# Transposes moved from the matrix engine to the DMA in a two-layer transformer kernel, with the second phase reordered

## The diff under test

All transposes of phase 2 and of its weights become DMA transposes (`turn`, 128 rows x 1024 columns, 256 KB each), issued from SyncE. The ternary weights of the second layer are turned from SBUF to SBUF. The second attention's weights are cast to bf16 in DRAM by GpSimd during phase 1 and turned when phase 3 loads them; the normalized rows are stored unturned and turned when phases 3 and 4 load them. FF1 weights come as 512 KB loads, four in the ring. The weights' absolute sums move to the tiles of FF2 (blocks 0 to 3), the ternary rounding is split between FF1 and FF2 (blocks 4 to 7), and the layer norm follows each tile instead of the next block's FF1. Buffers that outlive the phases hold early loads: FF1 weights and rows for phase 2, first key weights and rows for phase 3. The ring of softmax tiles grows from 6 to 8.

```diff
...
     K.s_w1t = [nc.dram_tensor(f"s_w1t{i}", [32, P, D], BF16) for i in (0, 1)]
     K.s_w2t = [nc.dram_tensor(f"s_w2t{i}", [32, P, D], BF16) for i in (0, 1)]
-    K.s_wT = {k: nc.dram_tensor("s_" + k + "T", [8, P, D], BF16) for k in ATTN1}
+    K.s_wb = {k: nc.dram_tensor("s_" + k + "b", [8, P, D], BF16) for k in ATTN1}
...
+        K.r16 = so.enter_context(nc.sbuf_tensor("r16", [P, 8 * D], BF16))
+        K.xnB = [so.enter_context(nc.sbuf_tensor(f"xnB{i}", [P, 4 * D], BF16)) for i in (0, 1)]
+        K.xk = K.xnB
+        phase1(K)
+        end_phase(K)
+        phase2(K)
...
+def turn(K, dst, src, done):
+    K.nc.sync.dma_start_transpose(dst.rearrange("p (j r) -> p j r", j=8), src).then_inc(done, 16)
...
-def prep_tern(K, L, m, off):
+def prep_tern(K, L, m, t, free):
     ve, S, v = K.ve, K.S, K.nc.vector
     s, val = K.wl_val[(L, 64 + m)]
     c = 0 if m < 32 else 1
-    t = K.tern[(off + m) % 2]
     ve.wait_ge(S.wl[s], val)
-    if ("w", L, off + m - 2) in K.T1.at:
-        ve.wait_ge(S.t1, K.T1.at[("w", L, off + m - 2)] + 1)
+    ve.wait_ge(*free)
...
+        if 8 <= n < 40:
+            k = n - 8
+            g.dma_start(K.s_wb[ATTN1[k // 8]].ap()[k % 8],
+                        K.W[ATTN1[k // 8]].ap()[(k % 8) * P:(k % 8 + 1) * P, :]).then_inc(S.wb, 16)
...
+        sp.wait_ge(S.stg[i], 16 * R1)
+    p2_load_xb(K, 0)
+    for L in range(R1):
+        p2_load_w1(K, L)
...
-def p2_prep_items(n, ft):
-    if n < 4 and ft % 4 == 1:
-        return 8 * n + ft // 4
-    if 4 <= n < 8 and ft % 2 == 1:
-        return 32 + 16 * (n - 4) + ft // 2
+def p2_tern_items(n, ft):
+    if 4 <= n < NF and ft % 4 == 1:
+        return 16 * (n - 4) + ft // 4
     return None
+def p2_late_items(n, tt):
+    return [16 * (n - 4) + 8 + 2 * tt + i for i in (0, 1)] if n >= 4 else []
+def p2_w1(K, L):
+    return K.r16[:, (L % R1) * 2 * D:(L % R1 + 1) * 2 * D]
...
 def p2_pe(K):
     pe, S, t = K.pe, K.S, K.nc.tensor
-    for n in range(NF + 1):
+    for n in range(NF):
         for ft in range(32):
             h = 32 * n + ft
-            if n < NF:
-                pe.wait_ge(S.w1_ld[h % R1], 16 * (h // R1 + 1))
-                pe.wait_ge(S.xb_ld[n % 2], 16 * (n // 2 + 1))
-                pe.wait_ge(S.a_g, h - 1)
-                xb = by_tile(K.xnB[n % 2], 4)
-                o = bank(K, h % 2).rearrange("p (a b) -> p a b", a=4)
-                for j in range(8):
-                    mm = t.matmul(o, K.w1r[h % R1][:, j * P:(j + 1) * P], xb[:, :, j, :],
-                                  start=j == 0, stop=j == 7)
-                mm.then_inc(S.p_f1, 1)
-            if n >= 1 and ft >= 6 and ft % 6 < 2 and ft < 26:
-                tl = 4 * (n - 1) + ft // 6 - 1
-                if ft % 6 == 0:
-                    k = K.T0.fill(("q", tl))
-                    pe.wait_ge(S.t0e, k)
-                    pe.wait_ge(S.v_q, tl + 1)
-                    ps = t16(K, 6, BF16)
-                    for j in range(8):
...
-        p2_gp_store(K, 30 + i)
-    p2_gp_store(K, 94)
-    p2_gp_store(K, 95)
+        if i >= 4:
+            p2_gp_store(K, i - 4)
...
+def p2_gp_store(K, m):
+    dst = K.s_w1t[1].ap()[m] if m < 32 else K.s_w2t[1].ap()[m - 32]
+    K.gp.wait_ge(K.S.trn[m % 2], 16 * (m // 2 + 1))
+    K.nc.gpsimd.dma_start(dst, K.stage[m % 2][:]).then_inc(K.S.stg[m % 2], 16)
...
+                p2_se_std(K, 4 * n - 1)
+            if n >= 1 and ft == 5:
+                p2_se_norm(K, 4 * n - 1)
+        for tt in range(4):
+            u = 4 * n + tt
+            if n < 4:
+                for i in range(4):
+                    prep_abs(K, 1, 4 * u + i)
+            if tt < 3 or n == NF - 1:
+                p2_se_std(K, u)
+                p2_se_norm(K, u)
...
+            m = p2_tern_items(n, ft)
+            if m is not None:
+                p2_ve_tern(K, m)
+            if n >= 1 and ft == 4:
+                p2_ve_norm(K, 4 * n - 1)
...
+            v.bn_aggr(mv[:, tt, :], K.bn2[:, tt * 12:(tt + 1) * 12]).then_inc(S.v_mv, 1)
+            for m in p2_late_items(n, tt):
+                p2_ve_tern(K, m)
+            if tt < 3 or n == NF - 1:
+                p2_ve_norm(K, u)
+def p2_ve_tern(K, m):
+    read = (K.S.trn[(m - NTS) % 2], 16 * ((m - NTS) // 2 + 1)) if m >= NTS else (K.S.trn[0], 0)
+    prep_tern(K, 1, m, K.tern[m % NTS], read)
...
+def p2_ve_norm(K, tl):
+    ve, S, v = K.ve, K.S, K.nc.vector
+    i = tl % 4
+    rs = K.rs2[:, i:i + 1]
+    ve.wait_ge(S.a_sd, tl + 1)
...
+def p2_load_w1(K, L):
+    K.sp.wait_ge(K.S.p_f1, 2 * (L - R1 + 1))
+    f = 2 * L % 32
+    K.nc.sync.dma_start(p2_w1(K, L).rearrange("p (t c) -> p t c", t=2),
+                        K.s_w1t[0].ap()[f:f + 2].rearrange("t p c -> p t c")
+                        ).then_inc(K.S.w1_ld[L % R1], 16)
...
+            m = p2_tern_items(n, ft)
+            if m is not None and m % 16 >= 1:
+                p2_sp_turn(K, m - 1)
+        if n == NF - 1:
+            p2_sp_ahead(K)
         for tt in range(4):
             u = 4 * n + tt
+            for m in p2_late_items(n, tt):
+                p2_sp_turn(K, m - 1)
             sp.wait_ge(S.v_acc, u + 1)
             s.dma_start(K.s_x1.ap()[u], K.xr[tt][:]).then_inc(S.x1_st[tt], 16)
+            if tt >= 1:
+                p2_sp_out(K, u - 1)
+        if n >= 4:
+            p2_sp_turn(K, 16 * (n - 4) + 15)
+    p2_sp_out(K, NT - 1)
...
+def p2_sp_out(K, u):
+    sp, S, s = K.sp, K.S, K.nc.sync
+    sp.wait_ge(S.v_q, u + 1)
+    s.dma_start(K.s_q1.ap()[u], K.qst[u % 2][:]).then_inc(S.q_st[u % 2], 16)
+    sp.wait_ge(S.a_x1, u + 1)
+    s.dma_start(K.s_xn1.ap()[u], K.xst[u % 2][:]).then_inc(S.xs_st[u % 2], 16)
+def p2_sp_turn(K, m):
+    sp, S = K.sp, K.S
+    sp.wait_ge(S.p_tern, 64 + m + 1)
+    sp.wait_ge(S.stg[m % 2], 512 + 16 * (m // 2))
+    turn(K, K.stage[m % 2][:], K.tern[m % NTS][:], S.trn[m % 2])
+def p2_sp_ahead(K):
+    sp, S = K.sp, K.S
+    sp.wait_ge(S.p_f1, 32 * NF)
+    for b in (0, 1):
+        p3_load_x(K, 0, b)
+    p3_load_wk(K)
...
-NP = 6
+NP = 8
...
     def load_w(dst, key, done, i0, i1):
-        s.dma_start(dst[:, i0 * D:i1 * D].rearrange("p (i c) -> p i c", i=i1 - i0),
-                    K.s_wT[key].ap()[i0:i1].rearrange("i p c -> p i c")).then_inc(done, 16)
+        for i in range(i0, i1):
+            turn(K, dst[:, i * D:(i + 1) * D], K.s_wb[key].ap()[i], done)
     if bi == 0:
         s.dma_start(K.xsr[:], K.W["L1_attn_xsa_scale"].ap().rearrange("(o f) -> o f", o=1)
                     ).then_inc(S.nx_ld, 16)
-        load_x(0)
-    load_w(K.wkT, "L1_attn_Wk", S.wk_ld[0], 0, 2)
+    else:
+        p3_load_wk(K)
     load_w(K.wvT, "L1_attn_Wv", S.wv_ld[0], 0, 4)
     load_w(K.wvT, "L1_attn_Wv", S.wv_ld[1], 4, 8)
-    for i in range(1, 4):
-        load_w(K.wkT, "L1_attn_Wk", S.wk_ld[i], 2 * i, 2 * i + 2)
-    load_x(1)
     if bi == 0:
         load_w(K.wqT, "L1_attn_Wq", S.wq_ld, 0, 8)
         load_w(K.woT, "L1_attn_Wo", S.wo1_ld, 0, 8)
+    else:
+        load_x(1)
...
+def p3_load_x(K, bi, ld):
+    for i in range(4):
+        turn(K, K.xk[ld % 2][:, i * D:(i + 1) * D], K.s_xn1.ap()[16 * bi + 4 * (ld % 4) + i],
+             K.S.xk_ld[ld % 2])
+def p3_load_wk(K):
+    for i in range(8):
+        turn(K, K.r16[:, i * D:(i + 1) * D], K.s_wb["L1_attn_Wk"].ap()[i], K.S.wk_ld[i // 2])
...
-        s.dma_start(K.q1[it % 3][:], K.s_q1.ap()[it]).then_inc(S.q1_ld[it % 3], 16)
+        turn(K, K.q1[it % 3][:], K.s_q1.ap()[it], S.q1_ld[it % 3])
...
```

More of the change, by code:

```diff
@@ L175, in emit_all @@
     S.wl = [sem(f"wn_ld{i}") for i in range(3)]
-    S.tl = [sem(f"tern_ld{i}") for i in range(2)]
+    S.wb = sem("attn1_cast")
     S.stg = [sem(f"stage_st{i}") for i in range(2)]
+    S.trn = [sem(f"tern_turned{i}") for i in range(2)]
     S.p_abs = sem("prep_abs")
@@ L206, in emit_all @@
         q.wait_ge(S.c_rdy, 1)
[L208 to L216, removed]
+    S.w1_ld = [sem(f"w1_ld{i}") for i in range(R1)]
+    S.xb_ld = [sem(f"xb_ld{i}") for i in (0, 1)]
+    S.xk_ld = [sem(f"xk_ld{i}") for i in (0, 1)]
+    S.wk_ld = [sem(f"wk_ld{i}") for i in range(4)]
+    S.p_f1 = sem("ff1_done")
+    with ExitStack() as so:
+        K.r16 = so.enter_context(nc.sbuf_tensor("r16", [P, 8 * D], BF16))
[4 more added lines that the diff above has]
+        phase2(K)
+        end_phase(K)
+        with ExitStack() as sk:
+            phase3_shared(K, sk)
+            for bi in (0, 1):
+                phase3(K, bi)
+                end_phase(K)
     phase4(K)
@@ L238, in t16, with spread_pe @@
     return K.ps[:, b * 512:(b + 1) * 512].bitcast(dt)
-def spread_row(K, dst, row, n, b0, loaded, done):
+def spread_pe(K, row, n, b0, loaded, done):
     K.pe.wait_ge(loaded, 16)
@@ L247, in spread_row, with spread_ve @@
     mm.then_inc(done, 1)
+def spread_ve(K, dst, n, b0, done):
     K.ve.wait_ge(done, 1)
     K.nc.vector.tensor_copy(dst, bank(K, b0, n // 512))
+def spread_row(K, dst, row, n, b0, loaded, done):
+    spread_pe(K, row, n, b0, loaded, done)
+    spread_ve(K, dst, n, b0, done)
+def turn(K, dst, src, done):
```

(117 more changed lines are left out.)

145 lines of the change are left out of this document (31 added, 114 removed).

## The computation

```
xn = layernorm(x)
x  = x + GLA(xn; Wq,Wk,Wv,Wg,bg,Wo) + ffn0(xn)      # gated linear attention, 16 heads of 64
xn = layernorm(x)
x  = x + attn1(xn; Wq,Wk,Wv,Wo,xsa_scale) + ffn1(xn)  # softmax attention over 2048 keys
ffn0(x) = gelu(x @ T(W1).T + b1) @ T(W2).T + b2       # 1024 -> 4096 -> 1024
T(W)    = clip(round(W / mean|W|), -1, 1)             # ternary weights
ffn1    : as ffn0, weights times mean|W|, inputs rounded to 8 bits by the row's maximum
```

## Baseline

| what | us |
|---|---|
| time, median of 3 (lowest to highest) | 4774.39 (4752.05 to 4817.44) |
| the profiled execution's own time / span of its slowest core | 4750.37 / 4749.3 |
| PE busy / DVE / ACT (whole span) | 4159.9 / 2329.6 / 2265.0 |
| phase 2, first FF1 matmul to last FF2 matmul | 883 to 2208 |
| phase 3, first projection | 2251 |
| phase 4, first FF1 matmul | 3789 |

### One profiled run, no edit

The page is one execution under the profiler, slowest core; times in us unless marked ns, Lnnn a source line. Parts: engine busy times, 40 slices in busy tenths (PEclk is TensorE's granted clock), DMA queues, the critical chain, the costliest instruction groups (busy, mean ns, idle before and its releaser), DMA issues.

```text
span 4749.3 us, 75420 instructions; the slowest of 8 cores (4697.4 to 4749.3 us)
## 1 busy us (share of the span) xinstructions
PE 4159.9 (88%) x27950; PEld 2054.1 (43%) x27950; DVE 2329.6 (49%) x3225; ACT 2265.0 (48%) x2843; POOL 272.5 (6%) x457
## 2 busy tenths in 40 slices
PE   2888888588798898887999899999989899999999
PEld 2777777233343344343422232432322244444444
DVE  1666887111211543442734444644444476666665
ACT  2675655223422432231289899269989422222221
POOL 0001122101100110110000000000000000000000
PEclk9999999699999999998999999999999899999999
DMA  8444554847645754661200101210110421111111
GB/s 157 141 147 143 178 161 138 223 145 219 207 132 167 240 169 143 194 206 66 95 18 14 37 28 50 91 34 4 29 37 28 143 104 45 45 45 45 45 45 36
DMA packets 202507, 497.95 MB, mean 105 GB/s; under 512 B 24869, under 2 KB 24997, under 8 KB 202151
## 3 DMA queue, kind: packets, MB, share of 16 engines
q1 hardware_dynamic: 142680, 298.07, 19.6%
q0 software_dynamic: 59472, 195.06, 14.5%
HBM read 386.10 MB, written 125.83 MB: 108 GB/s over the span
## 4 chain that ended last, share of the span: by engine, by line
PE 75%; DMA 10%; DVE 5%; DVEq 4%; issue 3%; ACT 2%; another core or an unknown queue 1%; ACTq 0%; SPq 0%; POOL 0%; POOLq 0%
PE ps L1683 9%; PE ps L1713 9%; PE ps L954 9%; PE ps L1311 7%; PE ps L482 7%; PE ps L1298 7%; DMA w1r<-s_w1t 6%; PE ps L908 5%; PE ps L1315 5%; PE ps L1270 3%; PE ps L1259 2%; PE ps L947 2%; DMA wnb<-L_ffn_W 2%; PE ps L1389 2%; PE ps L1350 2%
## 5 line engine op out<-in xcount | busy, mean ns | idle before, releaser
L1436 ACT ACTIVATE Pr<-ps,shc 128x1024 bf16<-128x1024 f32 x1024 | 1089.1, 1121 | 103.2 <-PE ps L1298 100.9
L908 PE MATMUL ps<-xnB,w1r 128*128 128x512 bf16 x2048 | 507.7, 401 | 144.5 <-DMA w1r<-s_w1t 131.6
L1001 ACT ACTIVATE hT<-ps,b1c 128x512 bf16<-128x512 f32 x256 | 175.5, 687 | 799.7 <-PE ps L908 799.4
L1729 ACT ACTIVATE h<-z 128x512 bf16<-128x512 f32 x256 | 161.3, 630 | 703.0 <-DVE z L1752 703.0
L1311 PE MATMUL ps<-Pr,vk 128*64 128x512 bf16 x2048 | 418.2, 404 | 69.5 <-DVEq L1517 69.1
L1683 PE MATMUL ps<-u,q 128*128 128x512 bf16 x2048 | 467.6, 382 | 10.4 <-DVE z L1752 5.5
L1713 PE MATMUL ps<-u,q 128*128 128x512 bf16 x2048 | 447.2, 379 | 0.0
L954 PE MATMUL ps<-w2t,hT 128*128 128x512 bf16 x2048 | 447.2, 379 | 0.0
L1298 PE MATMUL ps<-qT,kT 64*128 64x512 bf16 x2048 | 401.2, 387 | 12.8 <-ACT Pr L1436 2.5
L1315 PE MATMUL ps<-Pr,onesb 128*64 128x512 bf16 x2048 | 395.5, 381 | 0.0
L908 PEld LDWEIGHTS ps<-xnB,w1r 128*128 128x128 bf16 x2048 | 200.3, 102 | 392.6 <-issue 207.3
(11 more groups left out here) (188 smaller groups left out, 5743.8 us busy)
## 6 DMA issues: line engine op xcount, KB each, us to landing
wna<-L_ffn_W POOLq DMA_DIRECT2D x128, 512.0 KB, 4.7
w1r<-s_w1t SPq DMA_DIRECT2D x256, 256.0 KB, 7.3
wnb<-L_ffn_W POOLq DMA_DIRECT2D x128, 512.0 KB, 8.1
xt<-x_in SPq DMA_DIRECT2D x16, 1024.0 KB, 8.8
xr<-x_in SPq DMA_DIRECT2D x32, 512.0 KB, 9.9
s_x<-xr SPq DMA_DIRECT2D x32, 512.0 KB, 2.6
xk<-s_xn SPq DMA_DIRECT2D x16, 1024.0 KB, 5.5
x<-s_x SPq DMA_DIRECT2D x32, 512.0 KB, 3.3
```

The costliest lines, as they stand in the source:

```text
L908: mm = t.matmul(o, K.w1r[h % R1][:, j * P:(j + 1) * P], xb[:, :, j, :], start=j == 0, stop=j == 7)
L1436: a.activation(K.Pr[i % NP][:], bank(K, 2 * (i % 2), 2), AF.Exp, bias=K.shc[:], scale=0.125).then_inc(S.a_ex, 1)
```

## Timing with the edit

The kernel after takes 4569.02 us, the kernel before 4795.91 us (medians of four runs each).

The account below looks back on a forecast made before the run. TensorE, by what it waits for, was taken to set the end in phase 2; 230 us there, 30 at entry and 25 at exit won, 35 given back: 4774 - 285 + 35, about 4525 us, range 4400 to 4690.

Parts of the forecast that it names:

- the larger ring: Phase 2, FF1 weights: four 512 KB loads cover twice about 7 us against 7.3 us to land; most of 144.5 us wait goes.
- 15 us for the casts: Phase 1: the casts crowd its DMA and give back about 15 us.
- TensorE's time for the turns: Phase 2: turns of weights and quantized rows take TensorE 60.7 and 21.8 us; the change takes all turns off it.
- 320 us of waits and turns: Phase 2: of 1325 us, matmuls without waits need about 1006; some 320 us are waits and transposes.
- 230 us for the blocks: Phase 2's blocks: 230 of the 320 us of waits and transposes are won.
- near a plain load: Price of one DMA turn, for which no profile row existed: taken as near a plain load's.
- 30 us at the entry: Seam into phase 2: the first load of attention weights holds TensorE 30 us; 30 us are won.
- 25 at the exit: Seam from the last FF2 matmul to the key weights' landing, about 43 us: 25 us are won.
- 20 us for phase 3's turned loads: Phase 3: attention loads, now 256 KB turns in SyncE's one queue, delay the projections by about 20 us.
- The rival: Turns do not overlap, 7.3 us or more each, delaying attentions and FF1's weights: near 4840 us; slower by over 2% 0.11.

## Afterwards

### Why the prediction was right, and where its steps were not

The forecast was faster by some 250 us, to 4525 us in a range of 4400 to 4690; measured were 4569 us, a ratio of 0.958. Direction and range held. The gain of 182 us between the two profiles came for the most part from where the prediction sought it, phase 2. But the larger ring, which was to take most of the weight wait away, carried little of it by itself. The gains of the blocks and of the seams were put too high, by some 75 us, and a cost that did not come, 15 us for the casts, made up for a part of that.

**The main cause.** In FF1 of phase 2 before, TensorE's one order carried the turns of weights whose tiles came by DMA, and nearly all of the phase's DMA traffic stood there: 26 MB in the 97 us of block 1's FF1, with the DMA engines 0.89 busy, and 0.14 in FF2. The change takes the turns out of that order and much of the traffic out of FF1 (14 MB in 55.8 us), and blocks 1 to 3 run at 126.3 us each, where TensorE waits for next to nothing; 117.9 us of the 181.8 come from these three blocks. Of these 117.9 us, 73 are waits of TensorE that ended. The other 45 are busy time: 19 the matmuls of the turns, by the experiment that put them back, and by subtraction some 26 the same matmuls at a higher granted clock (FF1 stood at 0.88 to 0.93 before, 1.00 after). The prediction has no term for the clock.

Single parts were tried. The second attention's weights alone taken out of phase 2 (turns, loads and stores) shortened the three blocks by 48 us; the weights' sums put back into FF1 lengthened them again by 34; the smaller ring put back, by 13; TensorE's time for as many turns as before, put back without their waits, by 19. These come to 114 of 118, but the match is partly luck: half of those turns are the attention weights' own and so some 9 us are counted twice, some parts were measured on the kernel before and some on the kernel after, and the moved layer norm was not tried alone. How much of the 48 is the order and how much the traffic was not separated either.

**"four of 512 KB cover twice that, so most of the weight wait should go".** The prediction held that four loads of 512 KB in the ring, in place of four of 256 KB, would take away most of FF1's wait for its weights. This step failed as a price. It took the wait of 131.6 us as a term that can be subtracted. The larger ring alone, on the kernel before, cut the weight wait of blocks 1 to 3 from 56.8 to 3.9 us and the time by 28 us only (0.9941), for TensorE then waited 42 us for the attention weights' tiles. With those tiles out of phase 2 as well, it waited 36 us for ScalarE, whose order held the weights' sums before the GELU. A wait in the profile names who came last, not what the time would be without it. In the kernel after, where all of this has left FF1, the smaller ring put back costs 31 us of the whole time. The weight wait of the whole phase hardly shrank, to 107.2 us: it left blocks 1 to 3, but in blocks 4 to 7 it rose from 33 to 80 us.

**TensorE's time for the turns.** I counted them among 320 us of waits and turns. As such they are a small part: 16 turns of 8 matmuls a block, put back without their waits, cost 6.2 us in each of blocks 1 to 3 and nothing of the whole time (4569.6 us), since blocks 4 to 7 wait for DMA in any case. The 224 ns that the profile gives for one of their matmuls is a pipelined figure: 128 matmuls at 6.2 us are 48 ns each.

**230 us for the blocks.** They gave 195 (45.1 + 117.9 + 32.3). The shortfall is in blocks 4 to 7, which gave 32.3 us, 8 a block, and stayed 117 us above the pace of block 1. TensorE idles there about as long as before (94 us after 89). What I priced as near a plain load, the DMA turn, is dearer. With the 64 turns of ternary weights made plain copies the kernel took 4504.4 us, 65 less; blocks 4 to 7 fell by as much (49 in the median of the cores), and their weight wait from 80 to 37 us. It is the DMA engines' time that they take, 80 us of all 16 against 58 for the same 20 MB in FF1 of block 4, and not the place in SyncE's order: with FF1's loads issued by ScalarE instead the time stayed (0.962). The other 52 us remain when the copies are plain. Then the engines are 0.90 to 0.94 busy in FF1 of blocks 4 and 5 with the loads, copies and stores of the ternary tiles, but whether the traffic or the chain of two tiles and two stages holds them was not separated.

**30 us at the entry, 25 at the exit.** The entry gave 2.5 us to the first FF1 matmul. I had read 883 us as its start and 30 us as the stall; 883 is only the first piece of FF1 on the chain, the first matmul stood at 860.0 us, and TensorE waited 16.9 us for the first tile of attention weights:

```profile
860.04 5.21 PE L908 MATMUL ps<-xnB,w1r 128*128 128x512 bf16 x16 [3.47 <-DMA w1r<-s_w1t]
882.15 1.01 PE L354 MATMUL ps<-ident,ternb 128*128 128x128 bf16 x8 [16.89 <-DMA ternb<-L_attn_Wk]
```

The stall lay inside block 0, where it shows as part of that block's 45 us: the attention weights taken out alone gave 22 of them. The exit gave 11.6 us: the layer norm of the last tile still has to end, and the last ternary turn is issued only at 2029.9 us, 20 us after the last FF2 matmul. Here too the turns are what was priced too low: with plain copies in their place the seam takes 20 us in the median of the cores after 32, near the 18 that the prediction left of it.

**15 us for the casts in phase 1.** They cost nothing that shows: phase 2's first matmul came 2.5 us sooner in the kernel after, and with the casts added to the kernel before, without its early loads, it came at 858.3 us after 860.0 on the same core.

**20 us for phase 3's turned loads.** Phase 3 took 28.4 us more, so the step was right in its mechanism and somewhat low. 23 of the 28.4 are waits of TensorE. At the second sequence's start it waits 9.6 us for its turned key weights and 10.3 for its value weights, where before it waited 8.2 us there and then not at all for 70 us; over the first 70 us its granted clock is 0.84, where it was 0.96. The larger ring of softmax tiles also lies in phase 3 and was not tried alone.

**The rival.** Turns that do not overlap, at 7.3 us each, were to end near 4840 us. Back to back they overlap: 24 of them were issued in 36 us at phase 3's start, 1.5 us each. What they cost shows in blocks 4 to 7, as DMA time.

The waits of TensorE in phase 3 after (2030 to 3615 us) carry the last points. The wait of the first row is the exit of phase 2, not a load; the others are for the turned rows (`xnB`), value weights and key weights (`r`):

```profile
PE ps L1288 <- DMA xsr<-L_attn_xsa_scale: 31.5, 1, 31.5
PE ps L1391 <- DMA xnB<-s_xn: 19.0, 2, 9.6
PE ps L1300 <- DMA wvT<-s_L_attn_Wvb: 17.5, 4, 10.3
PE ps L1311 <- DMA r<-s_L_attn_Wkb: 9.6, 1, 9.6
```

### What to carry to other kernels

Before a wait is subtracted, look at what else in the same engine's order comes by the same DMA engines or from an engine with an order of its own: here, with one wait gone, the next took its place twice. Read the DMA share and GB/s by stage and not over the span; a stage at 0.89 beside one at 0.14 suggests that the work is in the wrong stage. Look at the granted clock of the stage beside its waits, for waits that end can give back busy time too. A transpose on the DMA takes nothing of TensorE's time, but here it paid only where the DMA engines had room.

### What the hardware showed that was not expected

A DMA turn takes about twice as much of the DMA engines' time as plain transfers of the same size. Where only turns of attention weights ran (2041 to 2077 us, 24 turns issued), the queue was full at 166 GB/s, in packets under 512 B:

```profile
DMA packets 23956, 5.97 MB, mean 166 GB/s; under 512 B 23955, under 2 KB 23955, under 8 KB 23955
## 3 DMA queue, kind: packets, MB, share of 16 engines
q1 hardware_dynamic: 23955, 5.96, 102.4%
```

FF1 of block 4 with plain copies, where loads, copies and stores are mixed, moved 322 GB/s at a share of 0.94. The Trainium skill ("Advanced Engine Details and Errata", X-Bar Transpose (TRN2)) calls transposing DMAs as fast as regular ones and expects 350 to 400 GB/s. This trace shows under half of that; the measurement decides.

A turn is also slow to issue. Eight of them hold SyncE for 11 to 13 us (1.4 to 1.6 us each), where the plain issue before them, of a small row, took 0.27 us (start us, us, what):

```profile
2040.08 0.27 SPq L1608 DMA_DIRECT2D xsr<-L_attn_xsa_scale  x1
2040.40 11.03 SPq L273 DMA_TRANSPOSE wvT<-s_L_attn_Wvb  x8
2051.48 13.04 SPq L273 DMA_TRANSPOSE wqT<-s_L_attn_Wqb  x8
```
